# Fused attention and feed-forward block: the planned engine orders are made with other durations, and constants and feed-forward weights are loaded at other times

**Trace summary.** How to read it: one execution, slowest core, us unless ns; L and a number is a source line. 1 busy time by engine, 2 the same in 40 slices (tenths; PEclk the granted TensorE clock), 3 DMA queues, 4 the chain that set the end, 5 groups by cost and what they waited for, 6 DMA issues and landing times.

```text
span 622.3 us, 15009 instructions; the slowest of 8 cores (610.1 to 622.3 us)
## 1 busy us (share of the span) xinstructions
PE 553.1 (89%) x5436; PEld 239.6 (39%) x5436; DVE 327.9 (53%) x735; ACT 357.1 (57%) x450; POOL 76.3 (12%) x124
## 2 busy tenths in 40 slices
PE   0999997998699999999999999999999799999524
PEld 0456632433244444433333333344444344343212
DVE  0113434742286556754665554764667645664376
ACT  0110062553266556676777677777878788989112
POOL 9412000224111012212010000000000000000000
PEclk9999998998699999999999999999999899999858
DMA  8999992237532045828240131004001401300201
GB/s 155 154 154 160 162 152 52 70 104 148 125 54 52 20 154 69 149 47 198 53 69 20 47 127 36 20 3 154 20 18 43 116 17 44 122 18 13 86 0 68
DMA packets 32136, 50.93 MB, mean 82 GB/s; under 512 B 11200, under 2 KB 13248, under 8 KB 32064
## 3 DMA queue, kind: packets, MB, share of 16 engines
q0 software_dynamic: 14976, 31.46, 28.7%
q1 hardware_dynamic: 17088, 18.51, 9.7%
HBM read 61.13 MB, written 8.52 MB: 112 GB/s over the span
## 4 chain that ended last, share of the span: by engine, by line
PE 52%; DMA 28%; DVE 8%; issue 5%; SPq 3%; POOL 1%; ACT 1%; DVEq 0%; ACTq 0%; POOLq 0%
PE fb L1029 28%; PE ps L1126 8%; DMA zscr<-rz 8%; DMA zg<-rzb 8%; DMA rzb<-zscr 8%; PE ob L1157 5%; DMA slot<-xT 5%; PE zb L1187 4%; PE ps L1029 3%; SPq L898 2%; ACT u L1244 1%; PE zb L1029 1%; PE fb L1098 1%; PE ob L1029 1%; DVE stat L1386 1%
## 5 line engine op out<-in xcount | busy, mean ns | idle before, releaser
L1244 ACT ACTIVATE u<-ps 128x1024 f16<-128x1024 f32 (+2 forms) x288 | 276.3, 977 | 153.3 <-PE ps L1126 152.0
L1126 PE MATMUL ps<-qT,kT 64*128 64x256 f16 (+3 forms) x864 | 110.3, 307 | 4.2 <-ACT u L1244 4.0
L1157 PE MATMUL ob<-u,vx 128*64 128x256 f16 (+3 forms) x864 | 109.8, 307 | 4.0 <-DVE u L1346 4.0
L1029 PE MATMUL fb<-wo_sb,slot 128*64 128x512 f16 x480 | 75.0, 396 | 12.3 <-POOL slot L964 6.1
L1029 PE MATMUL fb<-slot,wr 128*64 128x512 f16 x512 | 78.6, 391 | 0.7 <-DVE qT L1322 0.7
L1029 PE MATMUL fb<-wf_sb,xqT 128*64 128x512 f16 x480 | 70.0, 384 | 0.0
L1029 PE MATMUL fb<-wv_sb,slot 128*64 128x512 f16 x416 | 61.4, 390 | 4.8 <-DVE vx L1327 4.8
L1126 PEld LDWEIGHTS ps<-qT,kT 64*128 64x128 f16 x864 | 30.5, 94 | 84.7 <-issue 83.7
L1187 PE MATMUL zb<-u,cst_sb 128*1 128x256 f16 (+3 forms) x864 | 61.4, 301 | 0.5 <-DVE rzb L1355 0.5
L1157 PEld LDWEIGHTS ob<-u,vx 128*64 128x64 f16 x864 | 43.4, 110 | 44.0 <-issue 20.6
L1346 DVE SCALAR_TENSOR_TENSOR u<-u,cst_sb 128x256 f16<-128x256 f16 (+1 forms) x88 | 48.5, 560 | 15.0 <-ACT u L1244 14.4
(11 more groups left out here) (125 smaller groups left out, 548.6 us busy)
## 6 DMA issues: line engine op xcount, KB each, us to landing
x<-x_tok POOLq DMA_DIRECT2D x16, 512.0 KB, 4.9
out<-x SPq DMA_DIRECT2D x16, 512.0 KB, 3.6
rzb<-zscr SPq DMA_DIRECT2D x48, 128.0 KB, 3.0
slot<-xT POOLq DMA_DIRECT2D x16, 256.0 KB, 22.8
wr<-wk POOLq DMA_DIRECT2D x16, 256.0 KB, 8.4
wr<-wq POOLq DMA_DIRECT2D x16, 256.0 KB, 4.4
wk_sb<-wk POOLq DMA_DIRECT2D x8, 256.0 KB, 19.2
wv_sb<-wv POOLq DMA_DIRECT2D x8, 256.0 KB, 36.8
```

Of the source, the lines that this page charges most:

```text
L1029: m = tensor.matmul(bk[r:r + 64, :], src[:, at + r: at + r + 64], moving, start=start, stop=stop, tile_position=(0, r))
L1126: m = tensor.matmul(pt[:, ab * 512 + col: ab * 512 + col + w], kT[r:r + 64, p * T + kt * 128: p * T + (kt + 1) * 128], qT[r:r + 64, at + q ...
L1157: m = tensor.matmul(ob[r:r + 64, qo:qo + w], vx[:, at:at + 64], u[:, ab * 512 + col: ab * 512 + col + w], start=False, stop=(i == n - 1 an ...
L1244: scalar.activation(dst, src, AF.Square, bias=RSQRT2, scale=RSQRT2).then_inc(s_square, 1)
```

**Starting point.**

| | value |
|---|---|
| median of 3 runs | 621.59 us (619.32 to 623.85) |
| profiled execution, time / span of its slowest core (core 4) | 623.8 us / 622.3 us |
| spans of the 8 cores | 610.1 to 622.3 us |
| TensorE (PE) busy | 553.1 us, 89% |
| VectorE (DVE) busy | 327.9 us, 53% |
| ScalarE (ACT) busy | 357.1 us, 57% |
| GpSimd (POOL) busy | 76.3 us, 12% |
| mean granted TensorE clock, core 4 | 0.961 |
| moved by DMA | 50.93 MB |

**Computes.**

```python
# x: (8, 2048, 1024), one (2048, 1024) sequence for each core; 16 heads of 64
q = (x @ Wq.T) * 64 ** -0.5 ; k = x @ Wk.T ; v = x @ Wv.T       # split in heads
s = einsum('bhqd,bhkd->bhqk', q, k)
attn = where(causal, 1.0 + s + 0.5 * s * s, 0.0)
o = einsum('bhqk,bhkd->bhqd', attn, v) / (attn.sum(-1) + 1e-6)
x = layernorm(x + o @ Wo.T)
# feed-forward: x is quantized to int8 by row, weight_q is int8
x_scale = maximum(abs(x).max(-1), 1e-6) / 127
x_q = clip(round(x / x_scale), -128, 127)
y = (x_q @ weight_q.T) * x_scale * weight_scale + bias
out = layernorm(x + y)
```

**Modification.** The event model gets other numbers: matmul, signal and start-of-load times, durations of many work items, a check that the feed-forward residual is planned behind its bias, and `hop()`, by which the small transfers (gather, scratch write, broadcast read) are planned as starting only when the loads issued so far have landed. With other times the model gives other orders on all engines, so instructions all through the program change places. The bias item gets a higher urgency (2 instead of 4). Three things change beside the order: the constants (306 KB) are loaded when the fourth piece of x is in and the feed-forward scale and bias (512 KB each) when the last query weight is in, instead of at the start; the feed-forward weights are loaded only after the last norm of group 0; and the small epsilon sum that needs the constants stands in front of the first invert.

```diff
--- before.py
+++ after.py
@@ -32,10 +32,12 @@
 NU = 6
 LOOK = 3
 NB = 6
-SIGNAL_US = 0.08
-DRAIN_US = 0.25
-UNIT_US = 0.2133
-FORM_US = 0.1
+SIGNAL_US = 0.1
+DRAIN_US = 0.3
+UNIT_US = 0.219
+FORM_US = 0.11
+FIRST_US = 6.0
+LOAD_KB_US = 300.0
 POST_UNITS = [0, 138, 138, 138, 69]
 AHEAD = 6
 QRING = 8
@@ -106,7 +108,7 @@
     at = {}
     pe = {"now": 0.0, "form": None}
     seq = [0]
-    dma = {"free": 4.0}
+    dma = {"free": FIRST_US}
 
     def put(line, ready, us, urgency, name, then=None):
         seq[0] += 1
@@ -169,8 +171,12 @@
 
     def land(name, t, kb):
         t = max(t + 1.4, dma["free"])
-        dma["free"] = t + kb / 310.0
+        dma["free"] = t + kb / LOAD_KB_US
         at[name] = dma["free"] + 0.6
+
+    def hop(t, us):
+
+        return max(t, dma["free"]) + us
 
     def evac(n, ready):
 
@@ -198,16 +204,24 @@
                     return
             put("vector", wait, 0.7, 1, (w + "_v",) + of, then)
         elif kind == "V":
-            put("vector", ready, 0.9, 1, ("values",) + of, freed)
+            put("vector", ready, 0.72, 1, ("values",) + of, freed)
         elif kind == "S":
-            put("vector", ready, 1.1, 1, ("sums",) + of, freed)
+            put("vector", ready, 1.4, 1, ("sums",) + of, freed)
         elif kind == "A":
             put("vector", ready, 0.8, 1, ("resid1",) + of, lambda t: (freed(t), resid1(*of, t)))
         elif kind == "T":
             put("scalar", ready, 1.05, 1 if of[0] < NT - 2 else 0, ("integers",) + of, freed)
-            put("vector", ready, 1.3, 4, ("bias",) + of)
+            put("vector", ready, 1.3, 2, ("bias",) + of)
         else:
-            put("vector", ready, 1.6, 1, ("resid2",) + of, lambda t: (freed(t), resid2(*of, t)))
+            def go():
+                if ("bias", of[0]) not in at:
+                    return False
+                put("vector", max(ready, at[("bias", of[0])]), 1.6, 1, ("resid2",) + of,
+                    lambda t: (freed(t), resid2(*of, t)))
+                return True
+
+            if not go():
+                waiting.append(go)
 
     class Job:
 
@@ -357,9 +371,9 @@
     main += [load(("w", "Q", j), 512) for j in range(NP)]
     main += [load(("x", 2, i), 512) for i in range(4)]
     wo_after = [("K", 1, p) for p in range(NP)]
-    wf_after = [("Q", 1, p) for p in range(NP)]
+    wf_after = [("Q", 1, p) for p in range(NP)] + [("norm", NP - 1)]
     main += [load(("wo", h, i), 512, *wo_after) for i in range(4) for h in range(2)]
-    main += [load(("wf", h, i), 128, *wf_after) for i in range(4) for h in range(2)]
+    main += [load(("wf", h, i), 450, *wf_after) for i in range(4) for h in range(2)]
     main += [load(("x", 3, i), 512, ("A", 3, 0), ("A", 3, 1)) for i in range(4)]
     tiles_in = [load(("xl", t), 512, ("norm", t + 2) if t < NX1 else ("stored", t - NX1)) for t in range(NT)]
     ring_order = [j.name for ph in by_phase for j in ph if j.name[0] in "KQ" and j.name[1] >= 2]
@@ -425,9 +439,9 @@
 
         def squared(t):
             if diag:
-                put("vector", t, 0.55, 0, ("mask", s))
-
-        put("scalar", max(ready, at.get(("zsums", s - NU), 0.0)), 0.2 + cols * 2 * 0.00078, 0,
+                put("vector", t, 0.65 if cols > 256 else 0.42, 0, ("mask", s))
+
+        put("scalar", max(ready, at.get(("zsums", s - NU), 0.0)), 0.15 + cols * 2 * 0.00078, 0,
             ("square", s), squared)
         catch_up()
 
@@ -495,14 +509,14 @@
 
         def gather(t):
             put("sync", t, 0.5, 0, ("gather", kk),
-                lambda t: put("vector", t + 1.9, 0.55, 0 if g == LAST else 2, ("invert", kk),
-                              lambda t: put("sync", t, 2.2, 1, ("spread", kk), spread)))
+                lambda t: put("vector", hop(t, 2.2), 0.7, 0 if g == LAST else 2, ("invert", kk),
+                              lambda t: put("sync", t, hop(t, 2.1) - t, 1, ("spread", kk), spread)))
 
         def normed(t):
             at[("norm", kk)] = t
 
         def spread(t):
-            t = max(t + 2.6, at[("spill_a", kk)])
+            t = max(hop(t, 3.3), at[("spill_a", kk)])
             if g < 2:
                 put("gpsimd", t, 1.4, 0, ("norm_g", kk), normed)
             else:
@@ -549,9 +563,9 @@
 
     def moments1(a, b, ready):
         u = 0 if a >= NT - 2 else 2
-        put("vector", ready, 1.3, u, ("moments1", a, b),
+        put("vector", ready, 1.75, u, ("moments1", a, b),
             lambda t: put("scalar", t, 0.35, 0, ("root1", a, b),
-                          lambda t: put("vector", t, 1.5, u, ("scales", a, b),
+                          lambda t: put("vector", t, 1.9, u, ("scales", a, b),
                                         lambda t: [quantize(k, t) for k in range(a, b)])))
 
     quant = {"next": 0, "ready": {}}
@@ -586,9 +600,9 @@
 
     def moments2(a, b, ready):
         u = 0 if a >= NT - 2 else 2
-        put("vector", ready, 0.9, u, ("moments2", a, b),
+        put("vector", ready, 1.1, u, ("moments2", a, b),
             lambda t: put("scalar", t, 0.35, 0, ("root2", a, b),
-                          lambda t: put("vector", t, 0.3 + 0.95 * (b - a), u + 1, ("final", a, b),
+                          lambda t: put("vector", t, 0.3 + 0.8 * (b - a), u + 1, ("final", a, b),
                                         lambda t: [put("sync", t, 0.6, 2, ("store", k), stored(k))
                                                    for k in range(a, b)])))
 
@@ -878,7 +892,9 @@
 
     def sync_program(sync):
         lane = Lane(sync)
+        lane.wait_ge(s_x[0][3], 16)
         sync.dma_start(cst[:, :], d_cst).then_inc(s_cst, 16)
+        lane.wait_ge(s_wq[NP - 1], 16)
         sync.dma_start(wsb[:, :], d_wsb).then_inc(s_wsb, 16)
         sync.dma_start(biasb[:, :], d_biasb).then_inc(s_biasb, 16)
         for item in o.sync:
@@ -938,6 +954,7 @@
                 load_w2(wo, d_wo, *of, s_wo)
             elif kind == "wf":
                 lane.wait_ge(s_filled, max(filled("Q", 1, p) for p in range(NP)))
+                norm_wait(lane, NP - 1)
                 load_w2(wf, d_wf, *of, s_wf)
             elif kind == "ring":
                 which, c, j = of
@@ -1309,8 +1326,6 @@
 
         vector.memset(consts[:, 1:2], EPS_LN)
         vector.memset(junk[:, 0:1], 0.0).then_inc(s_const, 1)
-        vector.wait_ge(s_cst, 16)
-        vector.tensor_scalar(consts[0:64, 2:7], cst[0:64, 1216:1221], EPS_Z, None, ALU.add).then_inc(s_zconst, 1)
 
         def keys(c, p):
             bk = own("K", c, p)
@@ -1356,6 +1371,10 @@
 
         def invert(kk):
             b, w, g = o.buffer[kk][0], width(kk) // 32, kk // NP
+            if nth["invert", kk] == 1:
+                lane.wait_ge(s_cst, 16)
+                vector.tensor_scalar(consts[0:64, 2:7], cst[0:64, 1216:1221], EPS_Z, None,
+                                     ALU.add).then_inc(s_zconst, 1)
             lane.wait_ge(s_zg[b], 16 * z_in[kk])
             lane.wait_ge(s_zconst, 1)
             zc = consts[0:64, 2 + g: 3 + g]
```

**Predicted.** TensorE, busy 553.1 of 622.3 us, was taken to set the end, so gains come only from its idle stretches and clock. 3 + 8 + 4 = 15 us, less 3 us, from 621.6 gave 609.6; predicted 609.5 us, range 600 to 619.

**Effect.** Run time went down by 2.9%.

| | before | after |
|---|---|---|
| median time | 621.47 us (619.32 to 623.85, 4 runs) | 603.23 us (601.66 to 605.66, 4 runs) |
| ratio | | 0.9709 (95% interval 0.9661 to 0.9757) |
| profiled execution, time / span of its slowest core | 623.8 / 622.3 us (core 4) | 605.66 / 604.1 us (core 6) |
| PE / DVE / ACT busy, slowest core | 553.1 / 327.9 / 357.1 us | 549.9 / 327.4 / 360.0 us |
| mean granted clock, slowest core | 0.961 | 0.968 |

The kernel is 18.2 us faster. TensorE does the same work (5436 matmuls in both), and the engines are about as busy as before. In some executions one die runs at a lower clock; ratios, marks and the medians of the experiments leave these out (the marks of the changed kernel without the rule are of cores 0 to 3 alone).

A forecast was written before the change was run, and what follows sets the result against it.

The forecast's parts named there:

- the clock: TensorE between 120 and 200 us: of 6 us lost to a granted clock of 0.91, 4 us come back.
- The middle: TensorE from 80 to 200 us: 14.6 us idle and a low clock, mostly removed by delay-aware plans and later weight loads.
- the waits: TensorE idle between 80 and 200 us, behind a slow gather and a slow broadcast read: 3 + 5 us vanish.
- The start: TensorE's 14.7 us wait for the first piece of x: constants moved behind x make it 3 us shorter.
- The give-back of 3 us: New orders make new waits elsewhere, above all in the tail, where TensorE is often idle: 3 us lost.
- The rival: New waits in nearly full stages (200 to 400 us) and late feed-forward weights: 630 us; slower by over 1% had 0.07.

**Why the prediction was right in direction and range, and where its sum was off.**

The prediction was 609.5 us (range 600 to 619); the time was 603.23 us. In a few words it said: 3 us from an earlier start, 8 us from waits between 80 and 200 us that vanish, 4 us from the clock there, and 3 us given back by new waits elsewhere.

**The main cause.** The small transfers take long while big loads are in flight, and the old model planned them as if they did not. One 4 KB gather took 9.36 us where the model had 1.9. VectorE goes through its list in order, so it stood 7.03 us in front of the first invert while TensorE waited for the values cast behind it. With the rule that small transfers start when the issued loads have landed, the model puts the first invert 12 items later in VectorE's list, and in all five kernels planned with it the way from the first pair of heads to the fifth takes 24.9 us; in the three planned without it, it takes 30.3 to 34.9 us. Taking that rule out of the changed kernel made it lose 11 of its 18 us. Adding it to the old model, together with three new transfer times (0.1 to 0.7 us different from the old ones), made the kernel before 1.85% faster (11.5 us). All durations new and the loads as before gave the whole gain (ratio 0.9688); the loads moved and the old durations kept gave none (0.9985).

**The middle (predicted 8 us of waits and 4 us of clock): right in mechanism, the clock right in size, the waits about half.** From the first pair of heads to the thirteenth the kernel went from 124.4 to 115.3 us, 9.1 us, where 12 were forecast. By the medians of the cores TensorE's idle time there fell from 8.8 to 4.6 us, 4.2 us, and its time at the low clock from 10.2 to 1.7 us, which at half speed is 4.3 us. The forecast of the waits was read from one core: on core 4 TensorE was idle for 14.6 us, more than on any other. The way from the fifth pair to the ninth even took 2.4 us longer; there VectorE still stood in front of a later invert (4.80 us on core 6).

The gain has two causes. One is VectorE's wait in front of the first inverts, which the new order takes away. The other is the broadcast read of the last pair of group 0, which was slow (9.54 us) while the feed-forward weights were being loaded: with the rule and the three times in the old model the way from the ninth pair to the thirteenth still took 67.2 us, and with the loads moved too, 61.1 us, though no engine but GpSimd had another list. With all new durations and the weights loaded early it took 62.6 us: the last norm came at 155.91 us, later than the 153.71 us of the kernel that took 67.2, but the plan had put the output projection later too, and TensorE did not wait for the norm. So a plan that expects the late norm does about as well as a norm that comes earlier. The two are substitutes, and counting each by itself would count it twice.

The Trainium skill says in "DMA: Bandwidth & Descriptors", section "Queues, rings and completion order", that each DMA engine takes turns between queues, a whole packet from each at a time. By that rule a small transfer need not wait for every load issued ahead of it. The trace agrees in part: with only the loads moved, the gather left 4.44 us earlier and landed 2.07 us earlier, while the DMA engines were still busy for about half of the time (0.56 from 92 to 93 us); but it took 11.73 us for 4 KB. So whether it queues or shares is not shown; for a plan, "behind the loads" was the better number by far than 1.9 us.

**The start (predicted 3 us): the lead was there, and what it is worth at the end is not settled.** The first matmul came at 8.7 us where it had come at 14.0 (medians of the cores), and the first pair 3.7 us earlier. With only the loads moved, the first pair came 3.0 us earlier and the way to the fifth took 4.6 us longer: the loads ran out at about the same moment, and the gather came out of them with little change. With the rule and the three times in the old model, the moved loads gave 1.5 us at the first pair, and from the fifth to the ninth 1.7 us were lost. In these two the step that a lead at the start is carried to the end failed. With the constants put back to the start of the changed kernel, the ratios show no difference (0.9701 and 0.9709, with intervals that leave some 4 us open), and the cores ended 3.2 us later by the medians of the profiles.

**The give-back of 3 us had the wrong sign.** This is the term that made the forecast 6 us too slow, 4.0 us won instead of 3 us lost. The waits of the middle were counted 4 us too high, and that hid part of it: that the sum came as near as 6 us is in part luck. Behind the thirteenth pair the prediction expected new waits; instead the way from there to the end went from 410.3 to 406.3 us: 6.3 us won up to the last pair, less 2.3 us in the tail. Most of the 6.3 us is moved work: 54 feed-forward matmuls, some 7 us by an estimate from TensorE's busy time and clock, now come behind the last pair, where TensorE was idle for more than half of the time. Its idle time before the last pair fell by 2.1 us, but it was at the low clock for 10.2 us instead of 5.1. This part does not need the rule: without it the changed kernel took 351.4 us there, with it 351.2.

The kernel before with the rule and the three transfer times won 5.2 us in this stretch in another way, with the same matmuls as before: 3.0 us less idle time of TensorE, and no time at the low clock. From the thirteenth pair to the end the changed kernel takes 351.2 + 55.1 us; the rule, the three times and the moved loads take 352.2 + 52.2 us. So the work moved into the tail is no part that the gain needs.

**The rival (new waits in stages that had none, 630 us) did not come.** From 200 to 400 us TensorE of core 6 is busy for all of the 200 us.

**The clock.** In the kernel with the rule, the three times and the weights still loaded early, TensorE ran no matmul from 150 to 155 us, and its granted clock over 150 to 160 us was 0.66: at 1.2 GHz for a part of it, and back at 1.00 in the next five microseconds. With the loads moved too, it was busy through the same stretch at 1.00. The Trainium skill, "TensorE: Matmul & The Clock Gate", section "What's actually happening", calls the throttled state the default that activity releases; the trace agrees.

**What stays open.** The other new durations bring nothing on top of the rule, the three transfer times and the moved loads (0.9707 without them, 0.9709 with them), yet without the rule all new durations and the loads are worth 7 us (0.9885), and with the rule the other durations make up for the loads (0.9688 without any moved load). Which of them does it was not tried. The rule was not run without the three transfer times, so how the 5.2 us behind the thirteenth pair divide between the two is open, and so is which items removed the small waits there. Nor is it settled what the earlier start is worth.

**What to carry to other kernels.**

A fixed order made by an event model is as good as its worst duration: take from the trace how long a transfer takes while loads are in flight, not alone, and plan what consumes it there, since an in-order engine that waits in front of an early item holds everything behind it. Move loads away from the moment when a small transfer is on the way to the busiest engine; where loads are in flight the whole time, moving some of them only moves the wait. When several parts of a change mend the same wait, test them in pairs: here the moved loads gave 0 us alone, the rule with its three transfer times 11.5 us, and both together 18 us, while the other new durations could replace the moved loads. And look whether a test changes one thing: the three times that came with the rule leave 5 of the 11.5 us without a single cause.

**What the runs showed of the hardware that was not expected.**

A 4 KB gather from SBUF to SBUF took 9.36 us in the kernel before while the DMA engines were busy for 0.83 of the time, and 1.92 us some 22 us later, at a share of 0.48. The data moved in the two stretches was about the same (137 and 140 GB/s), so the GB/s do not tell how long a small transfer will take. The later one, from the chain of core 4 (start, us, what):

```profile
107.40 1.92 DMA zg<-rzb
```

In the kernel with only the loads moved a gather took 11.73 us while 141 to 172 GB/s were being moved. A 128 KB broadcast read took 9.54 us at 153 us, when 231 GB/s were moved in the five microseconds from 155 us; the median of the 48 such reads of the kernel before is 3.0 us.
